# Attention over two groups at once, in diagonal and turned 32x32 blocks of TensorE

## The chip, the cores and the metric

The program runs on 8 cores of one Trainium2 chip. The cores share no data: each takes 4 of the 32 batch items, and the metric is device microseconds of the slowest core. Engines are named as in the profile: PE (TensorE), DVE (VectorE), ACT (ScalarE), POOL (GpSimd), SP (SyncE, which issues most of the transfers).

## What is computed

A batch item is `x[128, 1024]` (128 channels, 1024 positions) with a context `ctx` of the same shape. Two layers run on it, four residual steps in all:

```
x = x + tanh(g0) * L0_xattn(norm(x), ctx, ctx)      # global linear attention, 8 heads of 16 channels
x = x + tanh(g2) * L0_ffn(norm(x))                  # 64 experts of rank 8, top 16 chosen
x = x + tanh(g1) * L1_xattn(norm(x), ctx, W...)     # windowed attention, window 16; the change is here
x = x + tanh(g3) * L1_ffn(norm(x))                  # quantised gated feed-forward

L1_xattn: q = Wq x + bq;  k = Wk c + bk;  v = Wv c + bv
          dots[h, t, w] = q[h, :, t] . k[h, :, t + w - 8] / 4
          out[h, :, t]  = sum_w softmax(dots)[h, t, w] v[h, :, t + w - 8]
          return Wo out + bo
```

## The kernel before

**The data.** Every engine has one queue, written out by hand, in which it works strictly in order; semaphores connect the queues. The four items of a core are called 0 to 3, and their steps are interleaved in each queue. Helper calls are written `step(item, group)`.

**Windowed attention.** The 1024 positions are 64 tiles of 16 positions. A tile takes a window of 32 keys. 16 tiles make a group, so an item has four groups, and a group's result fills one PSUM bank of 512 columns. The 8 heads of 16 channels are taken in 4 pairs of 32 partitions (`PAIRS`), so that each small matmul is 32x32 by 32 columns and uses row block c and column block c of PE: the four blocks on the diagonal. A group is 16 x 4 matmul calls of fp32; each fp32 call appears in the trace as two weight loads and two matmuls. `scores` makes the dots in this way, and `attend` makes the output from the transposed weights (`pT`) and values (`v_exp`).

**The order around attend.** For each group: `shift_scores` (DVE), `exp_scores` (ACT), `sum_weights` (DVE), `weights` (POOL), `turn_weights` (DVE, signals `wT_done`), `attend` (PE, signals `av_mm`), `keep_even` (ACT, waits for `av_mm`, copies the even heads out), `keep_odd` (DVE, waits for `keep_even`, adds the odd heads, signals `o_done`). After the fourth group `project_o` (PE) multiplies by Wo, `add_proj` (DVE) adds the result to x, and the norm and the feed-forward follow. Items 0, 1 and 2 have two PSUM banks for the groups, so the third group waits for the first to be taken out; item 3 has four banks.

**What lies between the attends.** PE interleaves the steps of other items between an item's groups. Around item 0 these are `keys_values(2)`, `out0(2)`, `turn_out0(2)`, `project_k(2)`; around item 1 the same for item 3. They have their own chain: `out0` needs `exp_q` of ACT and `scale_kvs` of DVE; `turn_out0` needs `norm_out0` of DVE. The queues of ACT and DVE have the matching calls in this order:

```
ACT, item 1: exp_k(3) keep_even(1,0) exp_q(3) make_whole(0,1) tanh_gate(0) keep_even(1,1)
             keep_even(1,2) copy_whole(0,1) keep_even(1,3) copy_k(3)
DVE, item 1: shift_k(3) keep_odd(1,0) sum_weights(1,3) gate_values(0) scale_kvs(3) turn_weights(1,2..3)
             norm_out0(3) keep_odd(1,1) add_out0(3) keep_odd(1,2) norm2_stats(2) norm1_stats(3)
             keep_odd(1,3) norm2(2) norm1(3) add_proj(1)
DVE, item 0: ... scale_kvs(2) ... norm_out0(2) max_k(3) add_out0(2) keep_odd(0,0..2) norm1_stats(2) keep_odd(0,3)
ACT, end:    keep_even(2,0) exp_scores(3,0) keep_even(2,1) exp_scores(3,1) make_whole(1,2) exp_scores(3,2..3)
DVE, end:    keep_odd(2,0) turn_values(3,0) quantize(1,2) shift_scores(3,2) turn_weights(2,2) sum_weights(3,0..1)
             shift_scores(3,3) keep_odd(2,1) turn_weights(2,3) turn_values(3,1) turn_weights(3,0..1) sum_weights(3,2)
             turn_weights(3,2) keep_odd(2,2..3) sum_weights(3,3) keep_odd(3,0) turn_weights(3,3) add_proj(2) ...
             keep_odd(3,1..3) quantize(2,1) add_proj(3)
```

The lines of the profile to know: L747 scores, L768 attend, L655 keys_values, L667 out0, L628 transposes (turn_out0, turn_rows, turn_z), L623 a 128x128 weight by two halves of 512 columns (project_k, project_o, project_q, project_v), L496 keep_even, L444 exp_q, L506 make_whole, L516 copy_whole, L1195 keep_odd, L1200 add_proj, L1189 turn_weights, L1092 norm_out0.

Of the kernel before, what the change touches and what calls it, by code (L numbers as in the profile page):

```python
# [29 lines left out]
P = 128  # L30
# [14 lines left out]
PACKED = [("wk", P), ("wv", P), ("wq", P), ("wo", P), ("kv_mask", P), ("ident", P), ("biases", 4), ("parity", 2),  # L45
# [16 lines left out]
def gated_layers(nc, x, ctx, ctxT, gates, packed, packed_bf, rows, router, AwT, BwT, wgT, wuT, wdT, out):  # L62
# [9 lines left out]
    with ExitStack() as stack:  # L72
# [130 lines left out]
        def bank_of(b, g):  # L203

            return g if all_banks[b] else g % 2
# [414 lines left out]
        def _(pe):  # L620
            def halves(ps, bank, lhsT, rhs, done):
                for n in range(2):
                    mm = nc.tensor.matmul(ps[:, bank + n, :], lhsT, rhs[:, n * HALF:(n + 1) * HALF], start=True, stop=True)  # L623
                mm.then_inc(done, 1)
# [127 lines left out]
            def attend(b, g, tiles):  # L752

                ps = ps_bc[b][:, bank_of(b, g), :]
                if 0 in tiles:
                    if g == 0:
                        pe.wait_ge(vT_done, 2 * b + 2)
                    if not all_banks[b]:
                        if g < 2:
                            pe.wait_ge(sub_done, GROUPS * b + g + 3)  # L760
                        else:
                            pe.wait_ge(o_done, GROUPS * b + g - 1)
                    pe.wait_ge(wT_done, GROUPS * b + g + 1)
                    pe.nop(nofuse=True)
                for i in tiles:
                    t = g * TPB + i
                    for c in PAIRS:
                        mm = nc.tensor.matmul(ps[c, i * 2 * HD:(i + 1) * 2 * HD], v_exp[b][c, t, :], pT[b][c, t, :],  # L768
                                              start=True, stop=True)
                if TPB - 1 in tiles:  # L770
                    mm.then_inc(av_mm, 1)

            def project_o(b):
                pe.wait_ge(o_done, GROUPS * (b + 1))
                halves(ps_bc[b], 0, wo, o_sb[b][:, :], proj_mm)
# [94 lines left out]
            rank_up(1, 7)  # L870
            attend(0, 0, FRONT)
            attend(0, 0, BACK)
            keys_values(2)
            attend(0, 1, FRONT)
            attend(0, 1, BACK)
            out0(2)
            attend(0, 2, FRONT)
            attend(0, 2, BACK)
            turn_out0(2)
            project_k(2)  # L880
            attend(0, 3, FRONT)
            attend(0, 3, BACK)
# [32 lines left out]
            gate_up(0, 0)  # L915
            attend(1, 0, FRONT)
            attend(1, 0, BACK)
            keys_values(3)
            attend(1, 1, FRONT)
            attend(1, 1, BACK)  # L920
            turn_whole(0, 1)
            out0(3)
            attend(1, 2, FRONT)
            attend(1, 2, BACK)
            turn_out0(3)
            project_k(3)
            attend(1, 3, FRONT)
            attend(1, 3, BACK)
# [32 lines left out]
            attend(2, 0, FRONT)  # L961
            attend(2, 0, BACK)
# [14 lines left out]
            scores(3, 3, BACK)  # L977
            attend(2, 1, FRONT)
            attend(2, 1, BACK)
            attend(2, 2, FRONT)  # L980
            attend(2, 2, BACK)
            turn_whole(1, 2)
            attend(2, 3, FRONT)
            attend(3, 0, FRONT)
            attend(2, 3, BACK)
            attend(3, 0, BACK)
            project_o(2)
            inner_down(1, 0)
            attend(3, 1, FRONT)
            inner_down(1, 1)  # L990
            attend(3, 1, BACK)
            attend(3, 2, FRONT)
            attend(3, 2, BACK)
            attend(3, 3, FRONT)
            attend(3, 3, BACK)
# [527 lines left out]
```

## Time and profile before

| what | value |
|---|---|
| time, median of 3 runs | 284.47 us (283.88 to 286.68) |
| profiled execution, slowest core (4) | span 293.2 us, granted clock 0.816 |
| profiled execution, core 2 | span 283.8 us, granted clock 0.897 |
| busy on the page's core: PE, DVE, ACT, POOL | 81%, 65%, 26%, 18% |
| chain that ended last, by engine | PE 66%, DVE 16%, issue 10% |

The span is the time from the first to the last instruction of a core, and the device time of that execution is the span of its slowest core and what lies around it. The page shows core 4. Core 2 of the same execution has a span close to the median of the runs, so the stretches are read on core 2. Groups of small matmuls are shown as one row with a count; "issue" is time in which an engine waited for nothing that the profile shows.

### The profile page before, as it was taken

The page shows a single profiled execution, that of the slowest core. Times are in us where ns is not written, and L with a number is a line of the kernel's source. Part 1 is how long each engine was busy: PE and PEld are TensorE (multiplying, and loading weights), DVE is VectorE, ACT ScalarE, POOL GpSimd, SP SyncE. Part 2 cuts the span into 40 slices and gives each one's busy share as a digit, 9 for nine tenths or more (in the row PEclk, how much of TensorE's full clock was granted, in tenths as well). Part 3 has the DMA queues.
Part 4 walks back from the last instruction along what each step waited for, and adds up shares of the span by engine and source line. Part 5 has one row for each costly group of instructions (what it writes and reads, how often), then busy time and mean ns, then how long its engine had stood idle before and what let it go on. Part 6 is the DMA issues. An engine that isn't in the chain of part 4 may idle for free.

```text
span 293.2 us, 10378 instructions; the slowest of 8 cores (274.8 to 293.2 us)
## 1 busy us (share of the span) xinstructions
PE 237.0 (81%) x4776; PEld 144.1 (49%) x4776; DVE 190.4 (65%) x373; ACT 77.3 (26%) x102; POOL 51.8 (18%) x63
## 2 busy tenths in 40 slices
PE   0497699998789968998999999999895569481844
PEld 0497384443345764654547756464564554330311
DVE  1567942106327768294977589579379977678993
ACT  1131330002321412401146124121731320232530
POOL 1000300000002200024121020240012332508002
PEclk9999988888868876888888888899996557776895
DMA  6999489800920040000000000000000020000003
GB/s 169 280 332 326 126 122 148 160 0 12 361 96 4 4 148 2 0 6 2 2 2 6 2 2 2 4 4 0 4 4 4 4 76 2 4 2 37 36 0 143
DMA packets 7835, 19.38 MB, mean 66 GB/s; under 512 B 608, under 2 KB 4832, under 8 KB 7024
## 3 DMA queue, kind: packets, MB, share of 16 engines
q1 hardware_dynamic: 7360, 15.58, 16.6%
q0 software_dynamic: 432, 3.15, 6.8%
q8 instruction: 37, 0.61, 0.9%
q14 instruction: 6, 0.05, 0.1%
HBM read 19.77 MB, written 2.10 MB: 75 GB/s over the span
## 4 chain that ended last, share of the span: by engine, by line
PE 66%; DVE 16%; issue 10%; ACT 3%; DMA 3%; SPq 1%; POOL 1%; DVEq 0%
PE half_a L699 9%; PE half_a L715 6%; PE half_b L623 6%; PE half_a L623 5%; PE half_b L768 5%; PE half_b L747 5%; PE half_b L699 3%; PE half_b L715 3%; DMA probs<-in_router 3%; PE half_a L667 2%; PE half_a L747 2%; DVE st L1021 2%; PE half_a L691 2%; PE half_b L797 2%; PE half_a L768 2%
## 5 line engine op out<-in xcount | busy, mean ns | idle before, releaser
L349 POOL TENSOR_TENSOR rs<-ve,neg_half 128x1 f32<-128x1 f32 x16 | 9.6, 600 | 130.5 <-DVE ve L1026 130.5
L768 PE MATMUL half_b<-pT,v_exp 32*32 32x32 f32 x1536 | 19.7, 208 | 8.3 <-issue 8.1
L768 PEld LDWEIGHTS half_b<-pT,v_exp 32*32 32x32 f32 x1536 | 17.5, 121 | 14.2 <-issue 13.9
L356 POOL TENSOR_TENSOR probs<-probs,p_rs 128x512 f32<-128x512 f32 x12 | 12.5, 1047 | 64.3 <-DVE p_rs L1183 64.3
L747 PEld LDWEIGHTS half_b<-k_pad,q_exp 32*32 32x32 f32 x1536 | 15.5, 111 | 13.9 <-issue 13.8
L1021 DVE BATCH_NORM_STATS2 st<-rows_x 128x6 f32<-128x512 f32 x32 | 20.5, 682 | 0.4 <-DMA rows_x<-in_x 0.2
L747 PE MATMUL half_b<-k_pad,q_exp 32*32 32x32 f32 x1536 | 17.6, 199 | 3.5 <-issue 3.5
L699 PE MATMUL half_a<-aw,key_own 128*128 128x512 f32 x32 | 18.2, 714 | 0.0
L715 PE MATMUL half_a<-bw,query_own 128*128 128x512 f32 x32 | 16.5, 659 | 0.0
L623 PE MATMUL half_a<-ctx_in,const 128*128 128x512 f32 x24 | 15.3, 772 | 0.7 <-ACT query_own L470 0.7
L1181 DVE TENSOR_REDUCE p_sum<-probs 128x16 f32<-128x512 f32 x12 | 8.0, 670 | 9.9 <-ACT probs L489 9.9
L496 ACT ACTIVATE o_sb<-half_b,const 128x256 f32<-128x256 f32 x12 | 5.6, 470 | 32.9 <-PE half_b L768 32.9
L797 PE MATMUL half_b<-wu,w_cols 128*128 128x512 bf16 x24 | 7.7, 481 | 6.3 <-ACT w_cols L516 6.3
L1053 DVE TENSOR_REDUCE k_nmax<-ctx_in 128x1 f32<-128x1024 f32 x4 | 4.9, 1220 | 10.7 <-DMA ctx_in<-in_ctx 10.7
L489 ACT ACTIVATE probs<-probs 128x512 f32<-128x512 f32 x12 | 7.3, 626 | 15.2 <-DVE probs L1176 15.2
L1172 DVE TENSOR_REDUCE n_max<-half_b 128x16 f32<-128x512 f32 x12 | 8.1, 675 | 4.7 <-PE half_b L747 4.7
L768 PE MATMUL half_a<-bw,aw 32*32 32x32 f32 x512 | 7.1, 214 | 4.4 <-issue 4.4
L377 POOL TENSOR_TENSOR rows_x<-scaled_down,rows_x 128x512 f32<-128x512 f32 x6 | 7.5, 1267 | 14.5 <-DVE scaled_down L1275 14.5
L699 PEld LDWEIGHTS half_a<-aw,key_own 128*128 128x128 f32 x32 | 6.6, 222 | 6.8 <-issue 6.6
L623 PE MATMUL half_b<-o_sb,const 128*128 128x512 f32 x12 | 8.6, 852 | 1.3 <-DVE o_sb L1195 1.3
L715 PE MATMUL half_a<-bw,scaled_down 128*128 128x512 f32 x16 | 9.5, 721 | 0.0
L747 PE MATMUL half_a<-k_pad,aw 32*32 32x32 f32 x512 | 7.1, 211 | 2.8 <-issue 2.7
(215 smaller groups left out, 480.2 us busy)
## 6 DMA issues: line engine op xcount, KB each, us to landing
row_const<-in_rows SPq DMA_DIRECT2D x1, 2304.0 KB, 13.8
ctx_in<-in_ctx SPq DMA_DIRECT2D x4, 512.0 KB, 6.3
rows_x<-in_x SPq DMA_DIRECT2D x4, 512.0 KB, 13.2
aw<-in_AwT SPq DMA_DIRECT2D x1, 2048.0 KB, 14.2
bw<-in_BwT SPq DMA_DIRECT2D x1, 2048.0 KB, 19.6
out<-rows_x SPq DMA_DIRECT2D x8, 256.0 KB, 2.1
ctxT_own<-in_ctxT SPq DMA_DIRECT2D x3, 512.0 KB, 8.2
wg<-in_wgT POOLq DMA_DIRECT2D x1, 1024.0 KB, 10.9
```

Source lines behind the costliest of these rows:

```text
L349: G.tensor_tensor(rs[i][:, n:n + 1], ve[i][:, n:n + 1], neg_half[:, :], ALU.pow).then_inc(rstd_done[i], 1)
L356: G.tensor_tensor(w, w, scale.unsqueeze(2).broadcast_to([P, TPB, 2 * HD]), ALU.mult).then_inc(w_done, 1)
L377: G.tensor_tensor(rows_x[c][:, half], scaled_down[h][:, half], rows_x[c][:, half], ALU.add).then_inc(out_ready[h], 1)
L623: mm = nc.tensor.matmul(ps[:, bank + n, :], lhsT, rhs[:, n * HALF:(n + 1) * HALF], start=True, stop=True)
L699: mm = nc.tensor.matmul(ps_a[a][:, 1, :], key_buf[a][:, j * P:(j + 1) * P], aw[:, j, :], start=(j == 0), stop=(j == NCH - 1))
L715: mm = nc.tensor.matmul(ps_a[a][:, 2 + n, :], zT[a][:, j * P:(j + 1) * P], bw[:, j, n * HALF:(n + 1) * HALF], start=(j == 0), stop=(j == N ...
L747: mm = nc.tensor.matmul(ps[c, i * 2 * HD:(i + 1) * 2 * HD], q_exp[b][c, t, :], k_pad[b % 2][c, t * HD:(t + 2) * HD], start=False, stop=(i ...
L768: mm = nc.tensor.matmul(ps[c, i * 2 * HD:(i + 1) * 2 * HD], v_exp[b][c, t, :], pT[b][c, t, :], start=True, stop=True)
L797: mm = nc.tensor.matmul(ps_bc[c][:, 2 + which, :], wholeT[h][which][:, j * P:(j + 1) * P], w[:, j, :], start=(j == 0), stop=(j == NCH - 1))
L1021: V.bn_stats(st[i][:, 6 * h:6 * h + 6], src[:, h * HALF:(h + 1) * HALF]).then_inc(stat[i], 1)
L1172: V.tensor_reduce(group(n_max[b // 3], g), s_ps, AX.X, ALU.max, negate=True).then_inc(max_done, 1)
L1181: V.tensor_reduce(group(p_sum[b // 3], g), group(probs[b], g), AX.X, ALU.add).then_inc(psum_done, 1)
```

## The change

`attend` takes two groups, a pair, at once. For each tile it issues the four matmuls of the even group on the diagonal blocks, and then the four of the odd group from the same row blocks into the next column block: pair c of the heads lands in block c+1 of the other bank. The odd groups' output is thus turned by 32 partitions, and the packed weights carry a second copy of Wo with its rows turned to match, with which `project_o` multiplies the odd groups (four matmul calls of 256 columns in place of two of 512). `PACKED` grows by 128 columns, 64 KB. A pair waits for the weights of both its groups. In PE's queue the eight attends of items 0 and 1 become two pairs each, placed after `keys_values` and after `project_k`; the first attend of item 2 moves from before `turn_whole(1,0)` to behind the last `scores(3,3)`. The queues of ACT, DVE, POOL and SP are as before.

```diff
-            def attend(b, g, tiles):
+            def attend(b, pair, tiles):
                 if 0 in tiles:
-                    if g == 0:
+                    if pair == 0:
                         pe.wait_ge(vT_done, 2 * b + 2)
                     if not all_banks[b]:
-                        if g < 2:
-                            pe.wait_ge(sub_done, GROUPS * b + g + 3)
+                        if pair == 0:
+                            pe.wait_ge(sub_done, GROUPS * b + GROUPS)
                         else:
-                            pe.wait_ge(o_done, GROUPS * b + g - 1)
-                    pe.wait_ge(wT_done, GROUPS * b + g + 1)
+                            pe.wait_ge(o_done, GROUPS * b + 2)
+                    pe.wait_ge(wT_done, GROUPS * b + 2 * pair + 2)
                     pe.nop(nofuse=True)
                 for i in tiles:
-                    t = g * TPB + i
-                    for c in PAIRS:
-                        mm = nc.tensor.matmul(ps[c, i * 2 * HD:(i + 1) * 2 * HD], v_exp[b][c, t, :], pT[b][c, t, :],
-                                              start=True, stop=True)
-                if TPB - 1 in tiles:
-                    mm.then_inc(av_mm, 1)
+                    for turn in range(2):
+                        g = 2 * pair + turn
+                        t = g * TPB + i
+                        ps = ps_bc[b][:, bank_of(b, g), :]
+                        for n, c in enumerate(PAIRS):
+                            to = PAIRS[(n + turn) % len(PAIRS)]
+                            mm = nc.tensor.matmul(ps[to, i * 2 * HD:(i + 1) * 2 * HD], v_exp[b][c, t, :], pT[b][c, t, :],
+                                                  start=True, stop=True)
+                        if i == TPB - 1:
+                            mm.then_inc(av_mm, 1)
@@ PE's queue, items 1 and 3 @@
+            keys_values(3)
             attend(1, 0, FRONT)
             attend(1, 0, BACK)
-            keys_values(3)
+            turn_whole(0, 1)
+            out0(3)
+            turn_out0(3)
+            project_k(3)
             attend(1, 1, FRONT)
             attend(1, 1, BACK)
-            turn_whole(0, 1)
-            out0(3)
-            attend(1, 2, FRONT)
-            attend(1, 2, BACK)
-            turn_out0(3)
-            project_k(3)
-            attend(1, 3, FRONT)
-            attend(1, 3, BACK)
             gate_up(0, 1)
             project_o(1)
@@ PE's queue, the end of items 2 and 3 @@
-            attend(2, 0, FRONT)
-            attend(2, 0, BACK)
             turn_whole(1, 0)
...
             scores(3, 3, BACK)
+            attend(2, 0, FRONT)
+            attend(2, 0, BACK)
+            turn_whole(1, 2)
             attend(2, 1, FRONT)
             attend(2, 1, BACK)
-            attend(2, 2, FRONT)
-            attend(2, 2, BACK)
-            turn_whole(1, 2)
-            attend(2, 3, FRONT)
-            attend(3, 0, FRONT)
-            attend(2, 3, BACK)
-            attend(3, 0, BACK)
             project_o(2)
             inner_down(1, 0)
+            attend(3, 0, FRONT)
+            inner_down(1, 1)
+            attend(3, 0, BACK)
             attend(3, 1, FRONT)
-            inner_down(1, 1)
             attend(3, 1, BACK)
-            attend(3, 2, FRONT)
-            attend(3, 2, BACK)
-            attend(3, 3, FRONT)
-            attend(3, 3, BACK)
             turn_whole(2, 0)
             project_o(3)
```

## Rows read from the trace of the kernel before

**Rows 1.** Spans and mean granted clock of two cores.

```profile
core 2: 283.8 us, clock 0.897
core 4: 293.2 us, clock 0.816
```

**Rows 2.** The page: busy time and counts of the engines; DMA queues.

```profile
PE 237.0 (81%) x4776; PEld 144.1 (49%) x4776; DVE 190.4 (65%) x373; ACT 77.3 (26%) x102; POOL 51.8 (18%) x63
...
q8 instruction: 37, 0.61, 0.9%
```

**Rows 3.** Timeline of PE, core 2, 209 to 221: start, duration, line, count, idle before.

```profile
209.58 0.31 PE L747 MATMUL half_a<-k_pad,aw 32*32 32x32 f32 x10
211.86 1.82 PE L747 MATMUL half_a<-k_pad,aw 32*32 32x32 f32 x118 [1.98 <-issue]
...
214.15 0.37 PE L747 MATMUL half_a<-k_pad,aw 32*32 32x32 f32 x9
215.59 1.77 PE L747 MATMUL half_a<-k_pad,aw 32*32 32x32 f32 x116 [1.08 <-issue]
...
219.20 1.83 PE L768 MATMUL half_b<-pT,v_exp 32*32 32x32 f32 x120 [1.68 <-issue]
```

**Rows 4.** Windows of core 2: length, busy per engine, granted clock, DMA share, GB/s.

```profile
93.90:95.50 1.60, 1.53 (x129) 1.25 (x128) 1.34 (x2) 0.00 (x0) 0.00 (x0) 1.00 0.00 0
...
215.50:217.40 1.90, 1.81 (x127) 1.79 (x128) 1.90 (x3) 0.00 (x0) 0.00 (x0) 0.50 0.04 9
```

**Rows 5.** Timeline of core 2 around item 0's attends, 95 to 114.

```profile
95.54 2.03 PE L655 MATMUL half_a<-ctxT_own,key_own 128*128 128x129 f32 x16
...
97.64 1.23 ACT L444 ACTIVATE query_own<-rows_x,nb,rs 128x1024 f32<-128x1024 f32 x1
...
106.47 1.17 PE L768 MATMUL half_b<-pT,v_exp 32*32 32x32 f32 x67 [4.20 <-issue]
...
114.11 1.98 PE L623 MATMUL half_b<-o_sb,const 128*128 128x512 f32 x4 [1.65 <-DVE o_sb L1195]
```

**Rows 6.** Timeline of core 2 around item 1's attends, 149 to 166.

```profile
149.35 1.29 PE L768 MATMUL half_b<-pT,v_exp 32*32 32x32 f32 x128
...
151.08 0.46 ACT L496 ACTIVATE o_sb<-half_b,const 128x256 f32<-128x256 f32 x1
...
151.22 2.06 PE L655 MATMUL half_a<-ctxT_own,key_own 128*128 128x129 f32 x16 [0.59 <-ACT key_own L438]
151.43 1.23 ACT L444 ACTIVATE query_own<-rows_x,nb,rs 128x1024 f32<-128x1024 f32 x1
...
152.57 1.14 ACT L506 ACTIVATE w_rows<-xs_up,neg_magic 128x1024 bf16<-128x1024 f32 x1
...
155.08 2.07 PE L667 MATMUL half_a<-kvs,query_own 128*128 128x136 f32 x16
...
157.78 1.22 DVE L1092 TENSOR_TENSOR norm_own<-half_a,r_den 128x1024 f32<-128x1024 f32 x1
...
158.78 1.00 ACT L516 COPY w_cols<-half_b 128x1024 bf16<-128x1024 bf16 x1
...
159.06 1.09 PE L628 MATMUL half_a<-const,norm_own 128*128 128x128 f32 x8 [0.69 <-DVE norm_own L1092]
...
165.66 1.98 PE L623 MATMUL half_b<-o_sb,const 128*128 128x512 f32 x4 [0.74 <-DVE o_sb L1195]
```

**Rows 7.** Timeline of core 2 from item 2's first keep_odd to item 3's last.

```profile
215.30 0.48 DVE L1195 SCALAR_TENSOR_TENSOR o_sb<-half_b,const,o_sb 128x256 f32<-128x256 f32 x1
...
224.66 0.70 DVE L1189 STREAM_TRANSPOSE pT<-probs 128x512 f32<-128x512 f32 x1
...
232.68 3.46 PE L623 MATMUL half_b<-o_sb,const 128*128 128x512 f32 x4 [0.23 <-DVE o_sb L1195]
...
236.18 1.28 DVE L1200 SCALAR_TENSOR_TENSOR rows_x<-half_b,bias,rows_x 128x1024 f32<-128x1024 f32 x1 [0.80 <-PE half_b L623]
...
246.30 1.48 DVE L1195 SCALAR_TENSOR_TENSOR norm_own<-half_a,const,norm_own 128x256 f32<-128x256 f32 x3
```

More of the change, by code:

```diff
@@ L42 @@
 SCALING = 2.0
-PACKED = [("wk", P), ("wv", P), ("wq", P), ("wo", P), ("kv_mask", P), ("ident", P), ("biases", 4), ("parity", 2),
+PACKED = [("wk", P), ("wv", P), ("wq", P), ("wo", 2 * P), ("kv_mask", P), ("ident", P), ("biases", 4), ("parity", 2),
           ("head_sel", HEADS)]
@@ L750, in scores @@
                     mm.then_inc(s_mm, 1)
-            def attend(b, g, tiles):
-                ps = ps_bc[b][:, bank_of(b, g), :]
+            def attend(b, pair, tiles):
                 if 0 in tiles:
-                    if g == 0:
+                    if pair == 0:
                         pe.wait_ge(vT_done, 2 * b + 2)
                     if not all_banks[b]:
-                        if g < 2:
-                            pe.wait_ge(sub_done, GROUPS * b + g + 3)
-                        else:
-                            pe.wait_ge(o_done, GROUPS * b + g - 1)
-                    pe.wait_ge(wT_done, GROUPS * b + g + 1)
+                        if pair == 0:
+                            pe.wait_ge(sub_done, GROUPS * b + GROUPS)
+                        else:
+                            pe.wait_ge(o_done, GROUPS * b + 2)
+                    pe.wait_ge(wT_done, GROUPS * b + 2 * pair + 2)
@@ L773, in project_o @@
             def project_o(b):
                 pe.wait_ge(o_done, GROUPS * (b + 1))
-                halves(ps_bc[b], 0, wo, o_sb[b][:, :], proj_mm)
+                n = HALF // 2
+                for g in range(GROUPS):
+                    mm = nc.tensor.matmul(ps_bc[b][:, g // 2, g % 2 * n:(g % 2 + 1) * n], wo[:, g % 2 * P:(g % 2 + 1) * P],
+                                          o_sb[b][:, g * n:(g + 1) * n], start=True, stop=True)
+                mm.then_inc(proj_mm, 1)
             def turn_whole(c, which):
@@ L870, in _ @@
             rank_up(1, 7)
+            keys_values(2)
             attend(0, 0, FRONT)
             attend(0, 0, BACK)
-            keys_values(2)
+            out0(2)
+            turn_out0(2)
+            project_k(2)
             attend(0, 1, FRONT)
             attend(0, 1, BACK)
[L876 to L882, printed above, removed]
             project_o(0)
@@ L1482, in chunked, with with_turned @@
         return wT.reshape(k // P, P, n).transpose(1, 0, 2)
+    def with_turned(wT):
+        return np.concatenate([wT, np.roll(wT, 2 * HD, axis=0)], axis=1)
     part, col = np.arange(P)[:, None], np.arange(2 * HD)[None, :]
@@ L1487 @@
     parts = {
-        "wk": a["L1_xattn_Wk"].T, "wv": a["L1_xattn_Wv"].T, "wq": a["L1_xattn_Wq"].T, "wo": a["L1_xattn_Wo"].T,
+        "wk": a["L1_xattn_Wk"].T, "wv": a["L1_xattn_Wv"].T, "wq": a["L1_xattn_Wq"].T, "wo": with_turned(a["L1_xattn_Wo"].T),
         "kv_mask": (head == np.arange(P)[None, :] // HD).astype(np.float32),
```

## The prediction, made before the changed kernel ran

> **What bounds the kernel now.** I read the spans of all cores first. The page's core 4 has span 293.2 at clock 0.816, core 2 of the same execution 283.8 at 0.897 [rows 1]; the median of the runs is 284.47, 0.7 above core 2, so core 2 is the one on which I count, and 0.7 is what I add to its span. A difference of under 1% is about what a measurement of this kernel can't tell from none.
>
> Then the page: PE is busy 81% and holds most of the chain that ended last, so PE's time looks like the thing to save. The timeline of PE says what that time is. In 209 to 221 the small matmuls come in bursts with idle time between them whose releaser is "issue": 10, then 1.98 us of nothing, then 118, and again 9 and 116 with 1.08 between, and 1.68 us before the next 120 [rows 3]. 10 and 118 are 128, and every resumption is 128 matmuls behind the one before (118, 9 and one wide matmul of L743 between 211.86 and 215.59). With their weight loads these are 256 instructions. The page has 4776 + 4776 PE instructions and 37 packets of the instruction queue, 0.61 MB in all: one packet for 258 instructions [rows 2]. So PE's program arrives in blocks of 256 instructions, only about one block ahead, and a block arrives at best 3.6 to 3.7 us after the last: 211.86, 215.59, 219.20 [rows 3]. A group of 128 small matmuls executes in 1.29 us [rows 6] or 1.8 [rows 3]; where several stand in a row PE waits for its program, not for its array.
>
> The Trainium skill ("Runtime: NRT & Kernel Launch", Instruction fetch mechanics) has the same 16 KiB block of 256 instructions, but gives PE a buffer of 2048 and calls the fetch hidden; the rows above disagree, and the measurement decides. By that page the terms below that are called a fetch stall would be nothing; that is the second rival.
>
> **What two column blocks per row block can give.** At clock 1.00 a group took 1.29 us [rows 4, 6]; less the last matmul's own 0.2 that is 8.5 ns a matmul. At clock 0.50 the same work took 1.83 for 120 [rows 3, 4], 13.6 ns. A wide pass of 512 columns costs 0.47 us at full clock (1.88 to 1.98 for four, [rows 5, 6]) and 0.87 at half (3.46 for four, [rows 7]); scaled to 32 columns, and four blocks at work at once, that is 7 and 13.5 ns. So at half clock the blocks are the limit and the turned blocks may relieve it, down to 8.5 ns or so: 0.6 us a group; at full clock they hardly are. Five of the sixteen groups ran at half clock, most of them between fetch stalls of 1 to 2 us that would swallow it. Gain: 0 to 3 us, taken as 0.5. `project_o` streams the same columns; its 8 more instructions cost nothing I can see. The 64 KB more of `const` delay the transfers queued behind it at the start, of which the router's is on the chain: 0 to 0.5, taken 0.3.
>
> **What the new order does.** This is the large term. PE's queue is reordered, the queues of ACT and DVE are not, and both work in order. A `keep_even` that waits for a later attend holds everything behind it on ACT, a `keep_odd` everything behind it on DVE. I follow each stage with the times of core 2.
>
> Item 1. `keys_values(3)` comes first and starts as before at 151.2, since it waited for ACT's exponential [rows 6]; the attend that filled 149.3 to 150.6 no longer does. It ends at 153.3. The pair then issues 512 instructions: 2.6 us of work and one fetch stall of 3.6 less the 1.3 to 1.6 that a block takes, 2.0: end 157.9. On ACT `keep_even(1,0)` stands ahead of `exp_q(3)` and `make_whole(0,1)`: before it ran at 151.08 [rows 6], now at 158.1. 0.47, 1.23 and 1.14 [rows 6] later, at 161.0, PE may go on with `turn_whole(0,1)`, and at 161.4 with `out0(3)`, which began at 155.08 [rows 6]. 2.07 for it, 1.9 for `norm_out0` on DVE (0.56 and 1.22) with PE idle, because the third attend isn't there to cover it, 1.09 for `turn_out0` [rows 6], 1.9 for `project_k`: 168.4. The second pair: 2.6 and 0 to 0.5 of fetch: 171.2. Now ACT's `copy_whole(0,1)` is behind `keep_even(1,2)` (0.47 and 1.00, [rows 6]), so `gate_up(0,1)` starts at 172.8; and on DVE `keep_odd(1,2)` holds two norm statistics of 1.7 each ahead of `keep_odd(1,3)`: 171.7 + 0.5 + 3.4 + 0.5 = 176.1. `project_o(1)` starts at 176.2 in place of 165.66 [rows 6]: **+10.5**.
>
> Item 0. `keys_values(2)` starts as before at 95.5 [rows 5]. The pair starts at 97.5 and meets its fetch stall amid the loads of the next context; before, a stall of 4.20 fell there [rows 5]. At best the block is there at 101.6, with that delay at 106.4; I take 103. Pair's end 103.4, `keep_even` and `exp_q(2)` 0.47 + 1.23 [rows 5, 6] to 105.1, `out0(2)` to 107.2, `norm_out0` to 109.1, then DVE has `max_k(3)` (1.5), `add_out0(2)` (1.2) and two `keep_odd` (1.0) ahead of the second pair: 112.8. That pair is 2.6 and a stall of 1.8, to 117.2; its two `keep_even`, and on DVE `keep_odd`, 1.7 of statistics, `keep_odd`: `project_o(0)` at 120.4 in place of 114.11 [rows 5]: +6.3, or +9.9 with the longer stall. I take **+7.5**.
>
> The end. Taking `attend(2,0)` out from before `turn_whole(1,0)` saves nothing: PE waits there for ACT's rows anyway. Behind `scores(3,3)` at 217.2 the first pair of item 2 has 512 instructions in two blocks: 219.2, 222.8, end 224.6. `keep_odd(2,0)` ran at 215.30 [rows 7], now at 225.3. From there to the end of `turn_weights(2,3)` DVE works without a gap, 215.30 to 225.36, 10.1 us [rows 7]: 235.4, and only then may the second pair start; 3.6 for a block and 1.8: 240.9. Two `keep_even`, two `keep_odd`: `project_o(2)` at 242.2 in place of 232.68 [rows 7]. 3.46 for it at half clock, 1.0 for `inner_down`, then item 3's first pair with the other `inner_down` within and a fetch stall: 251.9. On DVE `keep_odd(3,0)` stands ahead of `turn_weights(3,3)`, and both ahead of `add_proj(2)`: 251.9 + 0.2 + 0.47 + 0.5 + 0.7 = 253.8 in place of 236.18 [rows 7]. The last pair is done by 259, under the 10.1 us that DVE takes from `add_proj(2)` to the last `keep_odd`s at 246.30 [rows 7], so DVE carries it to the end: **+17.6**.
>
> Between these stages PE runs nearly without a gap (project_o to the next item's attends), so the shifts should add. The longer idle times pull the clock down: the last wide passes show what half clock costs, 1.5 us for four (3.46 against 1.98, [rows 5, 7]). One or two such steps in each of the first two stages: 0 to 6, taken 1.5.
>
> **Sum.** 10.5 + 7.5 + 17.6 + 1.5 + 0.3 - 0.5 = 36.9; 283.8 + 0.7 + 36.9 = 321.4.
>
> **Rivals.** *Forecast, the queues of ACT and DVE hold the chain:* 321, chance 0.74. For it: the queue orders, and that each held call is on the way to PE's next one.
>
> *The program is always there inside a pair:* blocks are loaded further ahead than I read, and the stalls of rows 3 come from elsewhere. Then the pairs lose 3 (item 0), 2 (item 1) and about 5 (the end, four pairs): 311. Chance 0.09; every resumption being 128 matmuls apart speaks against it.
>
> *The shifts overlap:* slack that I don't see between the stages takes up the first two, and only the end's 17.6 stays: 302. Chance 0.08. The idle times of PE between 116 and 200 are few and under 2 us, which speaks against.
>
> *The blocks are the bound and the pair gives all it can:* the price is half of sixteen groups' 1.29, 10.3 us, and it decides only if waits of ACT and DVE stay hidden: 284.5 - 10 = 274. Chance 0.05. The Trainium skill ("TensorE: Matmul & The Clock Gate", Packing small matmuls) reports such packing up to 10.6 times faster for 16 blocks, but in the same section lets weight loads overlap running matmuls only where the row block differs, by which the turned blocks gain nothing; here no row shows either, as only the diagonal is used.
>
> *Nothing moves by 1%:* gain and added waits cancel, 284. Chance 0.04.
>
> The range leaves out the last two and part of the 302 case: low 304, with item 0's short stall, no clock term and some slack; high 334, with item 0 at 9.9, the clock at 6 and 4 for what I mis-ordered. Faster 0.05, same 0.04, slower 0.91.
>
> **What would show it.** In the changed kernel's timeline: within each pair idle "issue" of about 2 us, 128 matmuls apart; exp_q (L444) of item 3 directly behind a keep_even some 7 us later than before; PE idle before L667 and L628; project_o 7, 18, 27 and over 30 us later, item by item. It would be wrong if exp_q runs before the pair ends, if DVE reaches `turn_weights(2,3)` soon after 225, or if a pair takes half the time of two groups and the stages don't move.

## The result

The changed kernel took **332.0 us** (median of four executions, 330.7 to 333.1) against 284.2 us (four executions, 283.6 to 286.7): ratio 1.170, interval 1.165 to 1.175. In a good part of all executions below, of the kernel before too, the cores of one die were granted a lower clock and ended some 10 us later; such executions are left out, so that some times stand on one execution.

The profiled execution took 333.1 us, with a span of 331.3 on core 7. Its page, of that core: the span, the busy times, the instruction queue, the shares of the chain that ended last, and three groups. The lines have moved by the change: L771 is `attend` now, L780 `project_o`, L793 `turn_whole`, L1083 `norm_out0`, L1180 `turn_weights`, L1186 `keep_odd`, L1191 `add_proj`.

```profile
span 331.3 us, 10402 instructions; the slowest of 8 cores (320.5 to 331.3 us)
...
PE 224.2 (68%) x4792; PEld 143.5 (43%) x4792; DVE 190.6 (58%) x373; ACT 77.1 (23%) x102; POOL 51.8 (16%) x63
...
q8 instruction: 37, 0.61, 0.8%
...
PE 48%; DVE 22%; issue 18%; ACT 5%; DMA 3%; POOL 2%; SPq 1%; DVEq 0%; POOLq 0%; ACTq 0%
...
L771 PE MATMUL half_b<-pT,v_exp 32*32 32x32 f32 x1536 | 17.4, 219 | 24.4 <-issue 19.7
...
L793 PE MATMUL half_b<-const_bf,w_rows 128*128 128x128 bf16 x60 | 5.9, 250 | 15.3 <-ACT w_rows L506 15.2
...
L771 PE MATMUL half_a<-bw,aw 32*32 32x32 f32 x512 | 6.0, 220 | 7.4 <-issue 5.6
```

The attends of the kernel before, core 2:

```profile
L768 PE MATMUL half_b<-pT,v_exp 32*32 32x32 f32 x1536 | 19.7, 206 | 11.0 <-issue 10.5 <-DVE pT L1189 0.6
...
L768 PE MATMUL half_a<-bw,aw 32*32 32x32 f32 x512 | 7.3, 215 | 3.8 <-issue 3.8
```

PE's work has hardly changed: as many packets of the instruction queue as in [rows 2], and 16 more matmuls with their weight loads. What has grown is the idle time. Ahead of the attends of items 0 to 2 it was 11.0 us, of which 10.5 issue, and 3.8 ahead of the four groups of item 3; after it is 19.7 of issue and 4.7 behind DVE, and 5.6 and 1.8 ahead of item 3. So PE waits some 11 us longer for its program, and 6 us longer for DVE's turned weights. Ahead of `turn_whole` (L793), which waits for ACT's `make_whole`, it is 15.3 us and was 3.4, and the rest must be found behind these.

The timeline of core 7 over item 0, the lines that answer to [rows 5] (start, duration, engine, line; idle before in brackets):

```profile
94.98 2.03 PE L655 MATMUL half_a<-ctxT_own,key_own 128*128 128x129 f32 x16 [1.41 <-DVE rows_x L1138]
96.94 0.87 PE L771 MATMUL half_b<-pT,v_exp 32*32 32x32 f32 x79
...
98.39 1.27 PE L771 MATMUL half_b<-pT,v_exp 32*32 32x32 f32 x128 [0.58 <-issue]
...
105.41 0.76 PE L771 MATMUL half_b<-pT,v_exp 32*32 32x32 f32 x49 [5.75 <-issue]
...
106.51 1.23 ACT L444 ACTIVATE query_own<-rows_x,nb,rs 128x1024 f32<-128x1024 f32 x1
...
107.79 3.56 PE L667 MATMUL half_a<-kvs,query_own 128*128 128x136 f32 x16 [1.62 <-ACT query_own L444]
...
117.69 1.69 PE L771 MATMUL half_b<-pT,v_exp 32*32 32x32 f32 x177
...
121.60 1.07 PE L771 MATMUL half_b<-pT,v_exp 32*32 32x32 f32 x79 [2.22 <-issue]
...
125.77 3.78 PE L780 MATMUL half_b<-o_sb,const 128*128 128x256 f32 x8 [3.10 <-DVE o_sb L1186]
```

Read it from the top. The first pair is cut after 79 matmuls and again 128 later, and the second cut lasts 5.75 us. `exp_q` (L444) comes right behind it and not at 97.64 as before. Then `out0` (L667) takes 3.56 us where the same work took 2.07 in item 1 of the kernel before [rows 6], and `project_o` 3.78 in place of 1.98 [rows 5]. The windows of the same core show the clock that goes with it (length, busy time of PE, PEld, DVE, ACT, POOL, granted clock, DMA share, GB/s):

```profile
99.00:105.00 6.00, 0.66 (x79) 0.55 (x66) 2.04 (x5) 0.00 (x0) 0.71 (x2) 0.63 0.55 178
...
107.00:111.00 4.00, 3.21 (x15) 3.21 (x16) 0.00 (x0) 1.10 (x2) 0.00 (x0) 0.53 0.00 0
...
266.60:268.30 1.70, 1.54 (x128) 1.41 (x128) 0.71 (x1) 0.01 (x1) 0.10 (x1) 0.50 0.06 13
```

While PE waited for its program (99 to 105) the granted clock fell, the mean of that stretch being 0.63, and it was near the lower of its two levels, 1.2 GHz, through `out0` (0.53).

The trace also has every packet of the instruction queue q8, of 16 KB or 256 instructions each, and they show what PE waits for. On core 7 one packet moves from 95.87 to 97.08 and the next from 103.05 to 103.99; PE resumes at 98.39 and at 105.41, 1.3 and 1.4 us behind their ends. On all cores of this run, the kernel before, `e1`, `e6` and `e9` to `e12`, PE idles 776 times for over 0.5 us on "issue", and 766 of these end 1.1 to 1.7 us behind the end of such a packet.

Item 1, core 7, which answers to [rows 6]:

```profile
164.77 2.06 PE L655 MATMUL half_a<-ctxT_own,key_own 128*128 128x129 f32 x16 [1.80 <-ACT key_own L438]
...
171.17 0.79 PE L771 MATMUL half_b<-pT,v_exp 32*32 32x32 f32 x69 [2.64 <-issue]
...
171.94 0.47 ACT L496 ACTIVATE o_sb<-half_b,const 128x256 f32<-128x256 f32 x1 [7.21 <-PE half_b L771]
172.31 1.23 ACT L444 ACTIVATE query_own<-rows_x,nb,rs 128x1024 f32<-128x1024 f32 x1
...
175.46 3.83 PE L667 MATMUL half_a<-kvs,query_own 128*128 128x136 f32 x16
...
181.19 1.09 PE L628 MATMUL half_a<-const,norm_own 128*128 128x128 f32 x8 [1.91 <-DVE norm_own L1083]
...
192.64 1.99 PE L780 MATMUL half_b<-o_sb,const 128*128 128x256 f32 x8 [1.51 <-DVE o_sb L1186]
```

ACT stood 7.21 us in `keep_even(1,0)`, and `exp_q(3)` could only run behind it, with `out0(3)` behind that and nothing on PE for 1.91 us ahead of `turn_out0`. The end, core 7, which answers to [rows 7]:

```profile
252.54 0.48 DVE L1186 SCALAR_TENSOR_TENSOR o_sb<-half_b,const,o_sb 128x256 f32<-128x256 f32 x1 [8.85 <-ACT o_sb L496]
...
261.71 0.70 DVE L1180 STREAM_TRANSPOSE pT<-probs 128x512 f32<-128x512 f32 x1
...
262.51 1.52 PE L771 MATMUL half_b<-pT,v_exp 32*32 32x32 f32 x126 [4.72 <-DVE pT L1180]
...
266.76 1.54 PE L771 MATMUL half_b<-pT,v_exp 32*32 32x32 f32 x128 [2.73 <-issue]
...
270.76 0.31 PE L771 MATMUL half_b<-pT,v_exp 32*32 32x32 f32 x2 [2.46 <-issue]
...
272.16 3.78 PE L780 MATMUL half_b<-o_sb,const 128*128 128x256 f32 x8 [1.08 <-DVE o_sb L1186]
...
284.13 1.24 DVE L1191 SCALAR_TENSOR_TENSOR rows_x<-half_b,bias,rows_x 128x1024 f32<-128x1024 f32 x1
```

DVE waited 8.85 us in `keep_odd(2,0)`, and from its start to the end of `turn_weights(2,3)` at 262.41 it took 9.9; only then could PE begin the second pair, after 4.72 us of nothing.

What the stages add: `add_proj` of items 0, 1, 2 and 3 starts at 116.1, 167.7, 236.2 and 251.7 before (core 2) and at 129.6, 194.7, 284.1 and 299.1 after (core 7). Each item adds: +13.5, +13.5, +20.9, and -0.5 for item 3; 47.4 in all. From item 3's `add_proj` to the end it is 32.1 and 32.2 us. Nothing between the stages took anything up.

### The profile page after: what moved, and what is told of

It reads as the page before. It is cut to its first block, busy times and chain, and to the rows that moved or that the text cites. A ratio compares the mean times of both kernels' runs of the same rounds, so it can differ in the third digit from the quotient of the medians.

```text
span 331.3 us, 10402 instructions; the slowest of 8 cores (320.5 to 331.3 us)
## 1 busy us (share of the span) xinstructions
PE 224.2 (68%) x4792; PEld 143.5 (43%) x4792; DVE 190.6 (58%) x373; ACT 77.1 (23%) x102; POOL 51.8 (16%) x63
## 4 chain that ended last, share of the span: by engine, by line
PE 48%; DVE 22%; issue 18%; ACT 5%; DMA 3%; POOL 2%; SPq 1%; DVEq 0%; POOLq 0%; ACTq 0%
PE half_a L699 6%; PE half_b L771 5%; PE half_b L747 4%; PE half_a L623 3%; DMA probs<-in_router 3%; DVE st L1012 3%; DVE am L1229 3%; PE half_a L667 3%; PE half_a L715 2%; PE half_b L623 2%; PE half_b L699 2%; PE half_b L715 2%; PE half_a L747 2%; PE half_b L780 2%; PE half_a L628 2%
## 5 line engine op out<-in xcount | busy, mean ns | idle before, releaser
L771 PE MATMUL half_b<-pT,v_exp 32*32 32x32 f32 x1536 | 17.4, 219 | 24.4 <-issue 19.7
L771 PEld LDWEIGHTS half_b<-pT,v_exp 32*32 32x32 f32 x1536 | 15.7, 118 | 28.8 <-issue 28.6
L1186 DVE SCALAR_TENSOR_TENSOR o_sb<-half_b,const,o_sb 128x256 f32<-128x256 f32 x12 | 5.7, 479 | 32.7 <-ACT o_sb L496 32.7
L356 POOL TENSOR_TENSOR probs<-probs,p_rs 128x512 f32<-128x512 f32 x12 | 12.5, 1047 | 65.2 <-DVE p_rs L1174 65.2
L747 PE MATMUL half_b<-k_pad,q_exp 32*32 32x32 f32 x1536 | 17.4, 195 | 6.1 <-issue 6.1
L747 PEld LDWEIGHTS half_b<-k_pad,q_exp 32*32 32x32 f32 x1536 | 15.2, 106 | 14.4 <-issue 14.3
L793 PE MATMUL half_b<-const_bf,w_rows 128*128 128x128 bf16 x60 | 5.9, 250 | 15.3 <-ACT w_rows L506 15.2
L623 PE MATMUL half_a<-ctx_in,const 128*128 128x512 f32 x24 | 14.6, 741 | 0.7 <-ACT query_own L470 0.7
L699 PE MATMUL half_a<-aw,key_own 128*128 128x512 f32 x32 | 15.0, 605 | 0.0
L715 PE MATMUL half_a<-bw,query_own 128*128 128x512 f32 x32 | 14.9, 604 | 0.0
L780 PE MATMUL half_b<-o_sb,const 128*128 128x256 f32 x24 | 9.6, 567 | 5.7 <-DVE o_sb L1186 5.7
L793 PEld LDWEIGHTS half_b<-const_bf,w_rows 128*128 128x128 bf16 x60 | 4.2, 111 | 18.2 <-ACT w_rows L506 17.6
L771 PE MATMUL half_a<-bw,aw 32*32 32x32 f32 x512 | 6.0, 220 | 7.4 <-issue 5.6
L1044 DVE TENSOR_REDUCE k_nmax<-ctx_in 128x1 f32<-128x1024 f32 x4 | 4.9, 1218 | 10.6 <-DMA ctx_in<-in_ctx 10.6
L780 PEld LDWEIGHTS half_b<-o_sb,const 128*128 128x128 f32 x24 | 6.5, 283 | 7.7 <-DVE o_sb L1186 6.5
## 6 DMA issues: line engine op xcount, KB each, us to landing
rows_x<-in_x SPq DMA_DIRECT2D x4, 512.0 KB, 13.5
```

The costliest lines, as they stand in the source:

```text
L356: G.tensor_tensor(w, w, scale.unsqueeze(2).broadcast_to([P, TPB, 2 * HD]), ALU.mult).then_inc(w_done, 1)
L699: mm = nc.tensor.matmul(ps_a[a][:, 1, :], key_buf[a][:, j * P:(j + 1) * P], aw[:, j, :], start=(j == 0), stop=(j == NCH - 1))
L715: mm = nc.tensor.matmul(ps_a[a][:, 2 + n, :], zT[a][:, j * P:(j + 1) * P], bw[:, j, n * HALF:(n + 1) * HALF], start=(j == 0), stop=(j == N ...
L747: mm = nc.tensor.matmul(ps[c, i * 2 * HD:(i + 1) * 2 * HD], q_exp[b][c, t, :], k_pad[b % 2][c, t * HD:(t + 2) * HD], start=False, stop=(i ...
L771: mm = nc.tensor.matmul(ps[to, i * 2 * HD:(i + 1) * 2 * HD], v_exp[b][c, t, :], pT[b][c, t, :], start=True, stop=True)
L780: mm = nc.tensor.matmul(ps_bc[b][:, g // 2, g % 2 * n:(g % 2 + 1) * n], wo[:, g % 2 * P:(g % 2 + 1) * P], o_sb[b][:, g * n:(g + 1) * n], s ...
```

## The experiments

The kernel before took 284.6 to 287.2 us beside the runs of `e1`, `e2`, `e7` and `e8`, 285.0 beside `e3` to `e6`, 284.2 to 286.7 beside `e9` to `e12`. Each time is compared with those.

**e1_no_turn: is anything of this the turned blocks?** The changed kernel with the odd group on the diagonal too.

```
-                            to = PAIRS[(n + turn) % len(PAIRS)]
+                            to = c
-  mm = nc.tensor.matmul(..., wo[:, g % 2 * P:(g % 2 + 1) * P],
+  mm = nc.tensor.matmul(..., wo[:, 0:P],
```

> The changed kernel with its pairs, its waits and its order, but the odd group back on the diagonal blocks and Wo unturned. Theory of the in-order queues: the array is hardly the limit, so the time stays near the changed kernel's 332, at 332 to 335, a little above it by what half-clock groups lose (128 matmuls took 1.54 us there with turned blocks against 1.83 for 120 on the diagonal). Rival, the turned blocks themselves slow PE or the copies out: the time falls below 325. Rival, the turned blocks gain fully: it rises by 5 or more, to 338 or above.

330.3 and 330.4 us; ratio 1.158, 1.149 to 1.167. That is the changed kernel's time (330.7 to 333.1), and 1.6 us below the range that I expected. The same stretch of the end on its core 3, first in the timeline:

```profile
255.53 1.93 PE L771 MATMUL half_b<-pT,v_exp 32*32 32x32 f32 x126 [4.72 <-DVE pT L1180]
259.51 1.93 PE L771 MATMUL half_b<-pT,v_exp 32*32 32x32 f32 x128 [2.05 <-issue]
```

and in the windows (the granted clock is the number behind POOL's):

```profile
259.60:261.40 1.80, 1.80 (x128) 1.71 (x128) 0.71 (x1) 0.00 (x0) 0.13 (x1) 0.50 0.04 10
```

At clock 0.50 a block of 128 takes 1.93 us on the diagonal and 1.54 with every second group turned (266.76 above). So the turned blocks do save 0.4 us a block at this clock; the other cores have the same two times to within 0.02 us. But the row stands behind a stall that is longer for it, 2.73 us against 2.05 here: from the block before to this one it is 3.98 us here (255.53 to 259.51) and 4.25 there. What the array saves, PE waits for its program. At full clock 128 took 1.27 turned (98.39 above), and on the diagonal 1.29 [rows 6], or 1.27 in the pairs of `e1`.

**e2_turned_only: the turn without the order.** The kernel before with `to = PAIRS[(n + g % 2) % 4]`, the second copy of Wo and the four calls of `project_o`.

> The kernel before with its order and its single groups; only the odd groups' blocks are turned, with the second copy of Wo and four matmul calls in project_o. Theory of the in-order queues: 284 to 286, the 64 KB more at the start costing 0 to 0.5. Rival, turned output, Wo's copy or the four calls cost something of their own: over 288.

285.6 us (one execution), within the 284.6 to 287.2 of the kernel before. No cost of the turned groups, of Wo's copy or of the four calls shows in that spread of 2.6 us.

**e3, e4, e5: the order of one item at a time.** The kernel before, diagonal blocks, with an `attend_pair` as in the change, and the new order in one stage alone: item 0, item 1, or the end (items 2 and 3). The edit of `e3_item0_only`:

```
+            keys_values(2)
-            attend(0, 0, FRONT); attend(0, 0, BACK); keys_values(2); attend(0, 1, ...)
+            attend_pair(0, 0, FRONT); attend_pair(0, 0, BACK)
             out0(2)
-            attend(0, 2, FRONT); attend(0, 2, BACK)
             turn_out0(2)
             project_k(2)
-            attend(0, 3, FRONT); attend(0, 3, BACK)
+            attend_pair(0, 1, FRONT); attend_pair(0, 1, BACK)
             project_o(0)
```

> The kernel before with diagonal blocks throughout, only item 0's attends paired and ordered as in the changed kernel. The predicted step says +7.5 (292); the changed kernel's trace puts add_proj(0) 14 us later than before. Theory that the stages add: 296 to 300. Rival, slack further on takes it up: under 290.

> As the run on item 0, for item 1 alone. The predicted step says +10.5 (295); the changed kernel's trace has 13 more between add_proj(0) and add_proj(1). Theory that the stages add: 295 to 298. Rival, slack takes it up: under 290.

> As the run on item 0, with only the order of items 2 and 3 changed: item 2's first attend behind the last scores, and pairs from there on. The predicted step says +17.6 (302); the changed kernel's trace has 21 more. Theory that the stages add: 301 to 306. Rival, the moved attend is hidden: under 292.

| order changed in | time (one execution each) | over 285.0 | my term |
|---|---|---|---|
| item 0 | 296.7 | +11.7 | 7.5 |
| item 1 | 297.6 | +12.5 | 10.5 |
| the end | 301.3 | +16.3 | 17.6 |
| sum of the three | | +40.5 | 35.6 |
| all at once (the changed kernel) | 332.0 | +47 | 36.9 |

All three lie in the ranges expected. Each stage costs by itself and the costs add, but together they are 6.5 us dearer than one by one. I can't say why from these runs; with one execution each, and one for the 285.0, a few us of it may be their spread (283.6 to 287.2 for the kernel before).

**e6_matched: do the queues of ACT and DVE hold the chain?** The changed kernel with those two queues put in the order in which PE now delivers. Item 1's part of ACT's:

```
-            keep_even(1, 0)
             exp_q(3)
             make_whole(0, 1)
             tanh_gate(0)
-            keep_even(1, 1); keep_even(1, 2)
+            keep_even(1, 0); keep_even(1, 1)
             copy_whole(0, 1)
-            keep_even(1, 3)
             copy_k(3)
+            keep_even(1, 2); keep_even(1, 3)
```

At the end, DVE gets both `turn_weights` ahead of `keep_odd(2,0)`, and `add_proj(2)` ahead of `keep_odd(3,0)`.

> The changed kernel, PE's queue untouched, with the queues of ACT and DVE put in order for it: exp_q, make_whole, copy_k and copy_whole ahead of the keep_evens that wait for a later attend, the scale, softmax and transposing steps ahead of such keep_odds. Theory that the held queues are most of the cost: between 290 and 308, with the issue stalls within the pairs and PE's uncovered waits for norm_out0 left. Rival, the fetch stalls within the pairs and the low clock are the cost: 320 or above.

310.2 us (one execution): 22 us recovered, and 2 us above the range that I gave. The timeline of its core 6:

```profile
97.57 1.27 PE L771 MATMUL half_b<-pT,v_exp 32*32 32x32 f32 x128 [0.58 <-issue]
...
103.76 0.76 PE L771 MATMUL half_b<-pT,v_exp 32*32 32x32 f32 x49 [4.92 <-issue]
...
104.45 3.72 PE L667 MATMUL half_a<-kvs,query_own 128*128 128x136 f32 x16
```

`out0` now follows the pair at once (it was 1.62 us behind). The stall inside the pair, and the slow `out0` behind it, stay. Queue order explains a bit under half of the loss; the other half doesn't go away with it.

**e7_nops: an attempt that told nothing.** 128 empty instructions ahead of PE's small matmuls should have moved the places of the stalls.

```
             spread_max(0)
+            for _ in range(128):
+                pe.nop(nofuse=True)
             router_keys()
```

> The kernel before with 128 empty instructions ahead of PE's first step, in time in which PE waits for its first data. Theory that PE's program arrives in blocks of 256 instructions: every issue stall moves by 128 instructions, 64 small matmuls; where the stall stood after 10 matmuls of a group of scores it stands about 74 into a group, and time stays within 1% of 284. Rival, the stalls belong to the steps at which they stand (a bank, a semaphore, the clock): they stay after 10, 9 and 8 matmuls of the same groups.

The places are those of the kernel before (behind 10 and 9 matmuls, as in [rows 3]), and so are the 37 packets; the empty instructions seem not to have reached the program. That by itself would as well fit the rival, so nothing is read from it. As a repeat of the kernel before it took 288.2 us.

**e9_shift: the same with real matmuls.** The kernel before with 32 small calls more, far ahead of the stretch of [rows 3].

```
             spread_max(0)
+            for i in range(8):
+                for c in PAIRS:
+                    nc.tensor.matmul(half_a[c, 2, i * 2 * HD:(i + 1) * 2 * HD],
+                                     ones[c, 0:2 * HD], ones[c, 0:2 * HD], start=True, stop=True)
             router_keys()
```

> The kernel before with 32 more small matmul calls (128 instructions) directly behind PE's first matmul, into a bank that is overwritten later. Theory that PE's program arrives in blocks of 256 instructions: every issue stall comes 64 matmuls earlier in the work; the group of scores in which PE went idle after 10 small matmuls now has it after about 74 of the group before or of its own, and the time stays within 2% of 284. Rival, the stalls belong to the steps at which they stand: still after 10, 9 and 8 matmuls.

288.1 us (one execution). A float32 call is two weight loads and two matmuls, so these are 64 matmuls, half a block. Core 7, the lines that answer to [rows 3]:

```profile
208.59 0.84 PE L747 MATMUL half_a<-k_pad,aw 32*32 32x32 f32 x75
...
211.14 0.66 PE L747 MATMUL half_a<-k_pad,aw 32*32 32x32 f32 x53 [1.71 <-issue]
...
212.05 0.84 PE L747 MATMUL half_a<-k_pad,aw 32*32 32x32 f32 x74
...
214.60 0.96 PE L747 MATMUL half_a<-k_pad,aw 32*32 32x32 f32 x54 [1.71 <-issue]
```

75 and 53, 74 and 54, in place of 10 and 118, 9 and 116: the stalls have moved by half a block and are still 128 apart. (64 matmuls more ahead of them should bring each stall 64 earlier in the work, from 10 to 74 of the group before; it stands at 75.) They hang on the place in PE's program, not on the data or on another engine. This is what the prediction had only read from the spacing.

**e8, e11, e10: half as many instructions in the attends.** Each call streams 64 columns in place of 32, two tiles at a time:

```
-                for i in tiles:
+                for i in tiles[::2]:
...
-                    mm = matmul(ps[to, i*2*HD:(i+1)*2*HD], v_exp[b][c, t, :], pT[b][c, t, :], ...)
+                    mm = matmul(ps[to, i*2*HD:(i+2)*2*HD], v_exp[b][c, t, :],
+                                pT[b][c, t:t + 2, :].rearrange("p a b -> p (a b)"), ...)
```

In these three the odd tiles are multiplied with the values of the even tile before them, so their own values are left out. PE has 1024 matmuls fewer, and the instruction queue 29 packets for 37. `e8_wide_attend` is the kernel before with this, `e11_changed_wide` the changed one, `e10_matched_wide` is `e6` with this.

> The kernel before with half the matmul calls in attend, each of 64 columns in place of 32: the odd tiles' own values are left out and the even tile's are used for both, so PE streams as many columns with 2048 fewer instructions, eight blocks of its program. Theory of the fetch: the issue stalls between 209 and 247 mostly go and the time falls by 4 to 12 us, to 272 to 280. Rival, the array's time bounds these stretches: 283 to 285.

> The changed kernel with the same halving of attend's calls (the odd tiles' own values are left out). Each pair's end comes earlier by its fetch stalls, 6 for item 0, 2.6 for item 1 and 5 to 7 at the end by the changed kernel's trace. Theory: 332 less 11 to 16, so 316 to 321. Rival, the array's time and not the program's arrival stretches the pairs: over 327.

> The run with matched queues (310), and in attend half the matmul calls with 64 columns each (the odd tiles' own values are left out), so a pair is 256 instructions and not 512. Theory that fetch stalls within the pairs are most of what the matched queues left: 292 to 299. Rival, PE's uncovered waits for norm_out0 and the low clock are what is left: over 304.

| | attend as it was | half the instructions |
|---|---|---|
| order before | 284.2 to 287.2 | 281.2 |
| changed | 330.7 to 333.1 | 308.3, 309.4 |
| changed, queues matched | 310.2 | 288.6, 289.1 |

`e8` misses its range by 1 us and `e10` and `e11` beat theirs, by 3 and 7 us. Read across: half the instructions are worth 4 us in the order before, 23 in the changed one, 21 with the queues matched. Read down: matching the queues is worth 22 and 20. The two parts are separate and add up, but they are not the whole loss: the order before gains 4 us by the halving too, so some 19 of the 23 belong to the change, and `e10` (288.9 in the mean) is 7.6 us above `e8`, which has the same attends. The group of the page above, in the trace of `e11`, core 1:

```profile
L771 PE MATMUL half_b<-pT,v_exp 32*32 32x64 f32 x768 | 11.0, 251 | 10.0 <-issue 5.3 <-DVE pT L1180 4.7
```

Item 0's first pair and `out0` in the timeline of `e10`, core 0:

```profile
97.18 1.01 PE L771 MATMUL half_b<-pT,v_exp 32*32 32x64 f32 x79
...
99.45 0.72 PE L771 MATMUL half_b<-pT,v_exp 32*32 32x64 f32 x49 [1.26 <-issue]
100.11 2.12 PE L667 MATMUL half_a<-kvs,query_own 128*128 128x136 f32 x16
```

In `e11` the idle time for issue ahead of the attends falls from 19.7 to 5.3 us, and item 3's 5.6 goes altogether; but busy time falls too, from 17.4 to 11.0 and from 6.0 to 3.6. These runs change both, so up to 8.8 of the 23 us may be shorter execution, and some 14 or more are the stalls and what hangs on them. In `e10` the pair's stall is 1.26 us in place of 5.75, and `out0` behind it takes 2.12 us: with the stall gone the clock holds (1.00 from 100.2 to 102.2, where it was 0.53 in the changed kernel's `out0`).

The start of `add_proj` by stage shows the same. Medians over the cores with a mean granted clock above 0.83, which are all of them but cores 4 and 5 of the kernel before and 0 to 3 of `e6`:

| | item 0 | item 2 | item 3 |
|---|---|---|---|
| before | 112.6 | 232.8 | 248.3 |
| changed | 124.5 | 276.4 | 291.6 |
| e6, queues matched | 121.1 | 251.1 | 272.2 |
| e11, half the instructions | 115.0 | 254.4 | 269.8 |
| e10, both | 109.0 | 232.3 | 251.0 |

Queues give back 3.4 us in item 0 and most of their gain later; the instructions give back 9.5 in item 0. By these medians the change costs 43.3 us up to item 3 (291.6 less 248.3), and 11.9 of that in item 0, much as `e3` has it; the other 4 us of the 47 are what the slowest core lost beyond the rest.

**e12_late_loads: item 0's stall in the kernel before.** The loads of the fourth context lie over the block that came 4.20 us late [rows 5]. The first of them, core 2 of the kernel before:

```profile
97.64 0.55 SPq L276 DMA_DIRECT2D ctxT_own<-in_ctxT  x1
```

Here they wait until item 0's third attend is done, and `max_k(3)`, which needs them, goes behind `add_proj(0)`.

```
             def load_ctxT(a):
                 if freed[a]:
                     after(kvs_mm, freed[a])
+                if a == 3:
+                    after(av_mm, 3)
...
-            max_k(3)
             add_out0(2)
...
             add_proj(0)
+            max_k(3)
             choose_top(2)
```

> The kernel before; the loads of item 3's context wait for item 0's third attend, and max_k(3) moves on DVE from before add_out0(2) to behind add_proj(0). Theory that the 4.2 us stall in item 0's third attend is a fetch held up by these loads: it shrinks to 1 to 2.5 us, and the slowest cores, which had the longest ones, gain 1 to 3 us: 281 to 283.5. Rival, the stall has nothing to do with the loads: it stays near 4 and the time at 284 or above.

281.7, 282.2 and 282.7 us against 284.2 to 286.7: ratio 0.988, 0.979 to 0.996. That is in the range expected, a gain of about 1% and hardly more than the spread, but no execution of the kernel before was as fast (283.6 at best). Core 7:

```profile
97.90 0.63 PE L770 MATMUL half_b<-pT,v_exp 32*32 32x32 f32 x50 [0.41 <-issue]
...
100.51 1.62 PE L770 MATMUL half_b<-pT,v_exp 32*32 32x32 f32 x128
...
102.21 0.55 SPq L276 DMA_DIRECT2D ctxT_own<-in_ctxT  x1
```

The third attend is one row of 128, where it was 61, 4.20 us of nothing, and 67; on the other cores at most 0.64 us of idle time is left in it, where the six cores of the table before had 2.05 to 4.20. Its eight cores start `add_proj(0)` between 109.0 and 111.9, those six between 108.8 and 116.1: what goes away is the late case. The packets show how. Before, the packet behind PE's resumption at 98.94 (core 2) began only at 104.05, 5.1 us later, and then took no more than 0.91 us; here the packet behind 97.90 (core 7) began at 98.97. So a packet of PE's program begins late where data loads are under way, and with the loads moved it doesn't. The other half of the edit, `max_k(3)`, was not what held the stage: before, DVE stood idle for PE for 2.72 us behind it, ahead of `add_out0(2)` at 109.57 (core 2).

## Why the prediction came out as it did

The direction, the three stages and what holds each of them were as forecast, and 332.0 lies in the range of 304 to 334; the middle, 321.4, was 10.6 low, since several terms of the sum were too small, the clock's above all. The steps:

**PE's program in blocks of 256 instructions, one block ahead.** Held, and shown: stalls stand 128 matmuls apart, `e9` moved them, and they end 1.1 to 1.7 us behind a packet of 256 instructions. The best spacing is a little shorter than my 3.6, 3.41 us (243.69 to 247.10 in the changed kernel, core 7). The Trainium skill ("Runtime: NRT & Kernel Launch", Instruction fetch mechanics) has the block, and calls the cost of crossing it mostly hidden. Here it isn't: 25.3 us of idle time for issue ahead of the attends in the changed kernel, 14.3 before. The rival built on that, 311, was wrong from the other side: fetch cost more than my terms for it, not less.

**What two column blocks give.** The direction held, the size is some 60% of what I gave, and it is worth nothing in time. I had them go from 13.6 ns down to 8.5 at half clock; the row of 128 in 1.54 us gives, less the last one's 0.2, 10.5 ns. At full clock nothing, as forecast. `e1` against the changed kernel puts the 0.5 us that I counted at zero or below. The Trainium skill ("TensorE: Matmul & The Clock Gate", Packing small matmuls) lets a weight load overlap a running matmul only where the row block differs; by that alone the turned blocks should have gained nothing. The trace doesn't bear that out for this pattern, where consecutive calls go from one row block to the next: 0.4 us a block between `e1` and the changed kernel, at the same clock. Whether it is the weight loads or the matmuls that overlap more, no run shows. Two column blocks for one gave 1.93 / 1.54 = 1.25, at half clock alone. The rival "the blocks are the bound", 274, was wrong.

**Item 0, +7.5: mis-sized.** Core 7 shows +13.5, `e3` +11.7. My steps as written gave +6.3, and 1.2 more for the chance of a longer stall. I took the block to be there at 103, with 106.4 as the worst case; it came at 105.4. From there every call is in the order I wrote. The pair ended at 106.2 (mine: 103.4), `out0` 1.5 us longer and `project_k` 1.7 longer at the lower clock, `project_o` began at 125.8 (mine: 120.4) and took 1.8 longer. I had also counted DVE's work ahead of the second pair to 112.8, but PE was not free before 117.7, so that wait never showed.

**Item 1, +10.5: its order right, its clock not.** Less the 13.5 us that item 0 had added, the pair ended at 158.4 (mine: 157.9), `exp_q(3)` at 160.0 (159.8), `out0(3)` began at 162.0 (161.4). It took 3.83 in place of 2.07, the second pair was 3.4 us late, and `project_o(1)` started at 179.1 (176.2). 2.9 us over.

**The end, +17.6: one stall short.** Less the 27.0 us of items 0 and 1, `keep_odd(2,0)` ran at 225.5 (mine: 225.3), `turn_weights(2,3)` ended at 235.4 (235.4). The second pair lay over three blocks, not two: 126, 128 and 2 matmuls, 4.25 and 4.0 us apart and not 3.6. It ended 3.2 us later than I had it, and `add_proj(2)` was 3.3 late. That DVE then carries the last part held: 32.2 us to the end as before.

**The clock, +1.5: mis-sized, and the step that failed.** I took "one or two such steps" of 1.5 us in the first two stages as 0 to 6 and counted 1.5. Over the whole of core 7, `out0` (L667, 32 matmuls) took 7.4 us in place of 4.2, the group of L623 with 24 wide passes, `project_k`'s among them, 14.6 in place of 11.5, `project_o` of items 0 to 2 9.6 in place of 7.4: 8.5 us more for the same work. Of that at least 5.0 in item 0 (1.5, 1.7 and 1.8, above) and 1.8 in item 1's `out0` lay on the path. I had the idle times and the price at half clock, and did not carry the one to each wide pass behind the other.

The sum: 6.0 (item 0), 2.9 (item 1) and 3.3 (the end) over, less the 1.5 that I had for the clock, is 10.7; 321.4 + 10.7 = 332.1.

**The queues hold the chain.** Held, and shown by `e6`. But my 0.74 was for "the queues" as one story, and the experiments split it in two of like size: the order of ACT's and DVE's queues 20 to 22 us, the instructions in a row on PE 21 to 23, of which 4 are there in the order before too, and up to 8.8 are their execution. In the terms I had 10 us of fetch stalls (the price of the second rival); with the clock that they let fall and the queues that they hold, it is some 14 or more (`e11`).

**The shifts overlap**, 302: wrong; the stages add, in the timeline and in `e3` to `e5`.

The blocks at the end came 4.25 and 4.0 us apart and not 3.6 in part because their packets took longer: 1.60 us for the one that began at 263.63, while 241 GB/s moved, mostly results on their way out, and 1.24 us for the one at 268.01, where the three ahead of 243.69, 247.10 and 250.55 took 0.91 to 1.05. They also began 0.1 to 0.2 us later behind PE's resumption; why the second took longer isn't shown.

**Still open:** the 6.5 us between the sum of the stages and the whole, and how the 23 us of `e11` divide between fetch and execution. `e10` is still 4 us behind the kernel before, and 7.6 behind `e8`; its item 3 comes 18.8 us behind item 2, against 15.5 before and 15.1 in the changed kernel, which points at where my matching put `keep_odd(3,0)`. That wasn't tried.

## What to carry to other kernels

Where small matmuls stand in a row, count instructions before columns: look for idle time for "issue" at a fixed distance in instructions, and put them between work of few instructions rather than next to one another. When one engine's order is changed, write down for every in-order queue which call now waits in front of which, and change those queues with it. Price a new idle time of PE twice, once for itself and once for the wide passes behind it at the lower clock.

## What the runs showed of the hardware

A block of 256 PE instructions came 3.41 to 4.0 us behind the last where 5 GB/s of data moved (243.69 to 247.10 and 266.76 to 270.76 in the changed kernel, core 7), 4.25 us beside 126 GB/s (262.51 to 266.76), and 7.0 us beside loads at up to 178 GB/s (98.39 to 105.41). In a row of small matmuls the next packet begins 1.0 to 1.1 us after PE has resumed (240.24, 243.69, 247.10 and 250.55 in the changed kernel), takes 0.9 to 1.6 us, and PE resumes 1.1 to 1.7 us behind its end. Beside the loads it began 4.7 us after PE had resumed, and moved no slower (0.94 us). Moving one pair of loads behind the stretch (on core 7 from 96.50 to 102.21) took the late case away (`e12`).

A float32 matmul of 32 x 32 with 32 columns repeats every 8.5 ns at full clock whether or not the next one uses another column block; with 64 columns, 79 took 1.01 us, 10.3 ns each less the last one's 0.2. Doubling the columns costs a fifth, so at 32 columns most of the pace is set by something that each instruction costs. At half clock it is 13.6 ns on the diagonal and 10.5 with the second group turned.
